# One DRAM table of expert rows, kept registers and seven in-place slots for the expert tiles of a two-layer transformer kernel

### Which function is being tuned?

```python
# x: (16, 128, 256), ctx_1024: (16, 128, 256)
x = x + L0_xattn(kv=ctx_1024, q=layernorm(x))
x = x + L0_ffn(layernorm(x))       # self attention, then the experts
x = x + L1_xattn(layernorm(x), ctx_1024, ctx_1024)
x = x + L1_ffn(layernorm(x))       # weighted sum of 8 of 32 adapters

# inside L0_ffn, for the rows xr (2048, 256) after attention and norm
logits = xr @ moe_gate_w + moe_gate_b
top_v, top_i = top_k(logits, 2)
wts = softmax(top_v, axis=-1)
chosen = max(top_i, axis=-1)
# expert e of 8: W1[e] (256, 512), W2[e] (512, 256)
hh = gelu(layernorm(xr @ W1 + B1, G, Bt), approximate=False)
out_e = (hh @ W2 + B2) * res_scale + xr
moe = out_chosen * sum(wts, axis=-1, keepdims=True)
```

### What does the change do?

- A DRAM tensor `table` is written once, early: for each expert and each of 128 partitions, the row of b1, the row of b2, scale and shift of the norm, and the result scale. A tile then takes one transfer from it where it took four.
- SyncE keeps the register with a tile's place from load to store, and TensorE keeps the one with its expert from `t_rows` to `t_out`.
- The tile's tensors are laid over one another (the result over its input, the transposed input over the hidden rows, the activated hidden rows in place), and seven slots stand where five stood. A slot is loaded again when its store has landed.
- `c_sum` moves from GpSimd (five short operations) to VectorE (four).
- The padding at the end of the values goes: keys lie behind values in each block's piece.
- In the planner SyncE's steps cost more than they did, the adapter loads come behind the first seven tile loads, and the third attention's scores wait no more for all keys. `G_LATE` is 16, so that its branch for late blocks is never taken.

```diff
-OWN, XSLOTS, CSLOTS, GSLOTS = 5, 5, 4, 5
+OWN, XSLOTS, CSLOTS, GSLOTS = 5, 7, 4, 5
+EROW = F + D + 2 * FC + 1
+G_LATE = 16
...
+    s.add(sp("table", 0), 1.4, begin=150.0)
-    for k in range(K_ADAPT):
-        s.add(sp("m_load", k), 1.2, dve("m_add", k - HALF) if k >= HALF else dve("r_count", 0), dve("ids", 0))
...
-        s.line(t, [("sp", "t_load", 1.6), ("pe", "t_rows", 0.23), ("act", "t_rows", 0.39), ("pe", "t_hid", T_HID), ("dve", "t_hid", 0.72),
+        s.line(t, [("sp", "t_load", 2.4), ("pe", "t_rows", 0.45), ("act", "t_rows", 0.39), ("pe", "t_hid", T_HID), ("dve", "t_hid", 0.72),
-                   ("sp", "t_store", 0.9)], *scattered, dve("r_count", 0))
+                   ("sp", "t_store", 0.45)], *scattered, dve("r_count", 0))
-            s.wait(sp("t_load", t), dve("t_out", u))
-            s.wait(dve("t_hid", t), sp("t_store", u))
+            s.wait(sp("t_load", t), sp("t_store", u))
+    for k in range(K_ADAPT):
+        s.add(sp("m_load", k), 2.0, dve("m_add", k - HALF) if k >= HALF else sp("t_load", XSLOTS - 1), dve("ids", 0))
-        s.wait(pe("scores", b, 2), *[dve("g_k", k) for k in range(B)])
-        s.wait(act("cross", b, 2), *[pe("g_kT", k) for k in range(B)], *[pe("g_v", k) for k in range(B)])
+        s.wait(act("cross", b, 2), *[pe(name, k) for k in range(G_LATE) for name in ("g_v", "g_k", "g_kT")])
...
-        (xe, xeT, hid, hT, b1_row, b2_row) = map(list, zip(*[carve(a, [ROW, D, F, F, F, D]) for a in own_arenas]))
-        ye = [h[:, 0:D] for h in hid]
+        (xe, hid, e_row) = map(list, zip(*[carve(all_own[:, v * XSIZE:(v + 1) * XSIZE], [ROW, F, EROW]) for v in range(XSLOTS)]))
+        xeT, hT, ye = [h[:, 0:D] for h in hid], hid, [x[:, 0:D] for x in xe]
...
+                elif name == "table":
+                    for at_n, n, src in ((0, F, "b1"), (F, D, "b2"), (F + D + 2 * FC, 1, "res_scale")):
+                        sp.dma_start(table[:, :, at_n:at_n + n], t[src].rearrange("(e a n) -> e a n", e=E, a=1).broadcast_to([E, P, n]),
+                                     allow_slow_non_contiguous=n == 1).then_inc(table_made, 16)
+                    for n in range(2):
+                        sp.dma_start(table[:, :, F + D + n * FC:F + D + (n + 1) * FC].rearrange("e p c -> p e c"), t["ln_gb"][:, n, :, :]).then_inc(table_made, 16)
...
                 elif name == "t_load":
-                    s.after("dve", "t_out", b - XSLOTS)
-                    n = sp.value_load(tblock_i[0:1, b:b + 1], min_val=0, max_val=BLOCKS - 1)
-                    sp.dma_start(xe[v], sorted_x[bass.ds(n * P, P), :]).then_inc(tile_in[v], 16)
+                    s.loaded(tile_stored[v], 16 * (b // XSLOTS))
+                    place[v] = sp.value_load(tblock_i[0:1, b:b + 1], min_val=0, max_val=BLOCKS - 1)
+                    sp.dma_start(xe[v], sorted_x[bass.ds(place[v] * P, P), :]).then_inc(tile_in[v], 16)
                     e = sp.value_load(texp_i[0:1, b:b + 1], min_val=0, max_val=E - 1)
-                    sp.dma_start(b1_row[v], t["b1"][bass.ds(e * F, F)].rearrange("(a n) -> a n", a=1).broadcast_to([P, F])).then_inc(tile_rows[v], 16)
-                    sp.dma_start(ecol[v][:, :, :], t["ln_gb"][:, :, bass.ds(e, 1), :].rearrange("p a o c -> p a (o c)")).then_inc(tile_rows[v], 16)
-                    sp.dma_start(rs[v][:, :], t["res_scale"][bass.ds(e, 1)].rearrange("(a n) -> a n", a=1).broadcast_to([P, 1])).then_inc(tile_rows[v], 16)
-                    sp.dma_start(b2_row[v], t["b2"][bass.ds(e * D, D)].rearrange("(a n) -> a n", a=1).broadcast_to([P, D])).then_inc(tile_rows[v], 16)
+                    sp.dma_start(e_row[v], table[bass.ds(e, 1), :, :].rearrange("o p n -> p (o n)")).then_inc(tile_rows[v], 16)
                 elif name == "t_store":
-                    n = sp.value_load(tblock_i[0:1, b:b + 1], min_val=0, max_val=BLOCKS - 1)
-                    sp.dma_start(sorted_x[bass.ds(n * P, P), 0:D], ye[v]).then_inc(tile_stored[v], 16)
+                    sp.dma_start(sorted_x[bass.ds(place[v] * P, P), 0:D], ye[v]).then_inc(tile_stored[v], 16)
...
                 elif name == "t_rows":
+                    expert[v] = pe.value_load(texp_i[0:1, b:b + 1], min_val=0, max_val=E - 1)
...
+                elif name == "c_sum":
+                    own.mark(dve.tensor_scalar(one, egap[:, b:b + 1], 1.0, None, ALU.add))
+                    own.join()
+                    own.mark(dve.reciprocal(inv, one))
+                    own.join()
+                    own.mark(dve.scalar_tensor_tensor(out=x1[u][:, D:D + 1], in0=egap[:, b:b + 1], scalar=inv, in1=inv, op0=ALU.mult, op1=ALU.add))
+                    own.join()
+                    s.end(dve.tensor_scalar(x1[u][:, D + 1:D + 2], x1[u][:, D:D + 1], 1.0, None, ALU.add))
```

More of the change, by code:

```diff
@@ L139, in all_steps @@
     for k in range(ZEROS):
-        s.add(sp("zero", k), 0.1, begin=24.0 + 1.9 * k)
+        s.add(sp("zero", k), 0.33, begin=24.0 + 1.9 * k)
     for k in range(E):
-        s.add(sp("w_up", k), 0.1, sp("zero", ZEROS - 1), begin=84.0 + 4 * k)
+        s.add(sp("w_up", k), 0.33, sp("zero", ZEROS - 1), begin=84.0 + 4 * k)
     for k in range(E):
-        s.add(sp("w_down", k), 0.1, sp("zero", ZEROS - 1), begin=120.0 + 4 * k)
-    s.add(sp("rows", 0), 0.5, begin=24.0)
+        s.add(sp("w_down", k), 0.33, sp("zero", ZEROS - 1), begin=120.0 + 4 * k)
+    s.add(sp("rows", 0), 2.2, begin=24.0)
+    s.add(sp("table", 0), 1.4, begin=150.0)
     s.add(dve("ids", 0), 0.9, sp("rows", 0), begin=60.0)
@@ L164, in all_steps @@
         s.add(pool("b_bias", b), 0.8, dve("b_norm", b), sp("rows", 0))
-        s.add(sp("keep_x", b), 0.1, pool("b_bias", b))
+        s.add(sp("keep_x", b), 0.33, pool("b_bias", b))
         s.line(b, [("pe", "b_k", 0.87), ("act", "b_k", 0.8)], act("b_T", b))
@@ L174, in all_steps @@
                    ("pool", "c_scatter", 1.05)], act("mix", b, 1))
-        s.line(b, [("act", "c_sum", 0.22), ("pool", "c_sum", 1.3)], dve("c_route", b))
-        s.wait(pool("c_scatter", b), pool("c_sum", b), *[sp("zero", k) for k in range(ZEROS)])
-        s.wait(act("c_sum", b), pe("c_out", b))
+        s.line(b, [("act", "c_sum", 0.22), ("dve", "c_sum", 0.85)], dve("c_route", b))
+        s.wait(pool("c_scatter", b), dve("c_sum", b), *[sp("zero", k) for k in range(ZEROS)])
+        s.wait(dve("c_sum", b), pe("c_out", b))
     for b in range(B):
@@ L191, in all_steps @@
     s.line(0, [("pe", "r_count", 0.3), ("dve", "r_count", 4.0)], *routed)
-    for k in range(K_ADAPT):
-        s.add(sp("m_load", k), 1.2, dve("m_add", k - HALF) if k >= HALF else dve("r_count", 0), dve("ids", 0))
-        s.add(dve("m_add", k), 0.75, sp("m_load", k), *[dve("m_add", k - 1)][:k])
-    s.line(0, [("pe", "m_row", 0.5), ("dve", "m_row", 0.45)], dve("m_add", K_ADAPT - 1))
     for k in W2_LATE:
         s.wait(sp("w_down", k), *[pool("c_scatter", b) for b in range(B) if b % SLOTS == OWN], *[sp("keep_x", b) for b in range(B) if b % SLOTS == OWN], *[sp("keep_c", b) for b in range(B) if b % SLOTS == OWN])
[L198 to L201, removed]
+    s.add(sp("w_kv3", 0), 0.33, *[pe("a_kv", b) for b in range(B)])
+    s.add(sp("w_q3", 0), 0.33, *[pe("a_q", b) for b in range(B)])
+    s.add(sp("w_o3", 0), 1.0, *[pe("b_res", b) for b in range(B)], pe("w_fold", 0))
+    s.add(sp("r_o3", 0), 0.33, *[pool("a_bias", b) for b in range(B)])
     for t in range(TILES):
-        s.line(t, [("sp", "t_load", 1.6), ("pe", "t_rows", 0.23), ("act", "t_rows", 0.39), ("pe", "t_hid", T_HID), ("dve", "t_hid", 0.72),
+        s.line(t, [("sp", "t_load", 2.4), ("pe", "t_rows", 0.45), ("act", "t_rows", 0.39), ("pe", "t_hid", T_HID), ("dve", "t_hid", 0.72),
                    ("dve", "t_stat", 1.25), ("pool", "t_rstd", 0.85), ("act", "t_norm", 0.83), ("pe", "t_hT", 0.45), ("act", "t_gelu", 1.5),
                    ("pe", "t_out", T_OUT), ("dve", "t_out", 0.5), ("dve", "t_stat2", 0.95), ("pool", "t_rstd2", 0.9), ("act", "t_norm2", 0.42),
-                   ("sp", "t_store", 0.9)], *scattered, dve("r_count", 0))
+                   ("sp", "t_store", 0.45)], *scattered, dve("r_count", 0))
         s.line(t, [("act", "t_weigh", 0.45), ("pool", "t_bias", 1.8)], act("t_rows", t))
@@ L210, in all_steps @@
         s.wait(pe("t_out", t), *[sp("w_down", k) for k in range(E)])
-        s.wait(sp("t_load", t), *[sp("keep_x", b) for b in range(B)], *[sp("keep_c", b) for b in range(B)])
+        s.wait(sp("t_load", t), sp("table", 0), *[sp("keep_x", b) for b in range(B)], *[sp("keep_c", b) for b in range(B)])
         u = t - XSLOTS
         if u >= 0:
-            s.wait(sp("t_load", t), dve("t_out", u))
-            s.wait(dve("t_hid", t), sp("t_store", u))
+            s.wait(sp("t_load", t), sp("t_store", u))
+    for k in range(K_ADAPT):
+        s.add(sp("m_load", k), 2.0, dve("m_add", k - HALF) if k >= HALF else sp("t_load", XSLOTS - 1), dve("ids", 0))
+        s.add(dve("m_add", k), 0.75, sp("m_load", k), *[dve("m_add", k - 1)][:k])
```

(99 more changed lines are left out.)

20 lines of the change are left out of this document (10 added, 10 removed).

### Where does the old version spend its time?

One profiled execution on the slowest core, in us unless ns is written; L12 is line 12 of the kernel. 1 busy time (PEld: TensorE's weight loads), 2 busy tenths in 40 slices (PEclk: granted clock), 3 DMA queues, 4 the chain that ended last, 5 costly groups with the idle time before them and its releaser, 6 DMA issues.

```text
span 717.0 us, 20474 instructions
## 1 busy us (share of the span) xinstructions
PE 625.4 (87%) x7944; PEld 475.0 (66%) x7944; DVE 433.8 (61%) x1245; ACT 370.5 (52%) x835; POOL 295.8 (41%) x728
## 2 busy tenths in 40 slices
PE   3999999999899999999885787798964799998987
PEld 3877777888777777788763355565653476766665
DVE  2635656687734564567895364557635876688543
ACT  1654465554455546555222464565683455755553
POOL 5244323245621221213732364455538875444222
PEclk9999999999999999999999799999995899999999
DMA  6999843500110100100243444344321111110000
GB/s 190 300 313 295 274 164 125 165 9 32 60 46 25 60 10 17 31 2 10 75 159 113 129 126 120 106 130 110 104 87 52 35 33 39 32 60 3 9 24 30
DMA packets 70463, 66.45 MB, mean 93 GB/s; under 512 B 16856, under 2 KB 63328, under 8 KB 70368
## 3 DMA queue, kind: packets, MB, share of 16 engines
q1 hardware_dynamic: 67872, 60.63, 27.7%
q0 software_dynamic: 1536, 4.33, 1.9%
q10 hardware_dynamic: 960, 0.20, 0.1%
HBM read 37.65 MB, written 27.29 MB: 91 GB/s over the span
## 4 chain that ended last, share of the span: by engine, by line
PE 44%; SPq 7%; ACT 7%; DVE 6%; issue 5%; POOL 2%; DMA 2%; POOLq 0%; DVEq 0%
PE ps L877 11%; PE ps L869 5%; PE ps L946 5%; PE ps L1081 4%; ACT pts L1145 4%; PE ps L927 4%; PE ps L884 4%; PE ps L959 4%; PE ps L1070 3%; PE ps L905 2%; PE ps L942 1%; SPq L724 1%; DMA arenas<-sorted_x 1%; SPq L720 1%; SPq L725 1%
## 5 line engine op out<-in xcount | busy, mean ns | idle before, releaser
L1292 DVE TENSOR_REDUCE negmax<-ps 128x16 f32<-128x2048 f32 x48 | 109.9, 2289 | 61.7 <-PE ps L927 61.7
L1145 ACT ACTIVATE pts<-ps 128x1024 f32<-128x1024 f32 x96 | 93.1, 1021 | 58.5 <-PE ps L946 58.1
L869 PE MATMUL ps<-ident,arenas 128*128 128x128 f32 x452 | 77.0, 283 | 36.1 <-DMA arenas<-sorted_x 17.1
L869 PEld LDWEIGHTS ps<-ident,arenas 128*128 128x128 f32 x452 | 54.0, 144 | 58.4 <-issue 21.1
L774 POOL CAST parts<-negmax 128x16 bf16<-128x16 f32 x48 | 10.5, 218 | 140.1 <-DVE negmax L1292 133.4
L758 POOL TENSOR_TENSOR rstd<-mv,minus_half 128x1 f32<-128x1 f32 x64 | 36.6, 572 | 72.2 <-DVE mv L1258 71.2
L1081 PE MATMUL ps<-w,arenas 128*128 x176 | 46.4, 414 | 7.5 <-ACT arenas L1197 2.3
L1081 PEld LDWEIGHTS ps<-w,arenas 128*128 128x128 f32 x176 | 34.7, 204 | 18.5 <-issue 13.8
L1070 PE MATMUL ps<-w,arenas 128*128 x88 | 44.9, 641 | 1.3 <-ACT arenas L1197 0.8
L946 PE MATMUL ps<-arenas 32*128 32x128 f32 x960 | 44.6, 302 | 0.0
L942 PE MATMUL ps<-maxT,sel 32*128 32x128 bf16 x768 | 44.3, 218 | 0.0
(11 more groups left out here) (333 smaller groups left out, 1539.8 us busy)
## 6 DMA issues: line engine op xcount, KB each, us to landing
sorted_x<-zeros SPq DMA_DIRECT2D x29, 528.0 KB, 5.9
w<-in_w SPq DMA_DIRECT2D x16, 512.0 KB, 4.8
arenas<-in_b SPq DMA_DIRECT2D x22, 256.0 KB, 2.7
arenas<-sorted_x SPq DMA_DIRECT2D x22, 132.0 KB, 2.1
arenas<-in_b SPq DMA_DIRECT2D x22, 128.0 KB, 3.1
sorted_x<-arenas SPq DMA_DIRECT2D x22, 128.0 KB, 2.0
c_in<-in_ctx SPq DMA_DIRECT2D x16, 128.0 KB, 2.7
pts<-cT_keep SPq DMA_DIRECT2D x16, 128.0 KB, 2.4
```

The source lines that it names most:

```text
L869: last = pe.transpose(dst[:, n * P:(n + 1) * P], x, ident[:, :])
L1145: ins = act.activation(pts[n % 2][:, k * 8 * P:(k + 1) * 8 * P].rearrange("p (a k) -> p a k", a=2), x_all4[:, 2 * k:2 * k + 2, :], ACT.Exp ...
L1292: s.end(dve.tensor_reduce(negmax[n % 2][:, :, :], x_all4.rearrange("p r (g k) -> p r g k", g=4), AX.X, ALU.max, negate=True))
```

### How fast was the old version?

| what | value |
|---|---|
| time, median of 3 runs | 721.28 us (718.1 to 722.26) |
| the profiled execution's own time | 719.43 us |
| its span in the profile | 717.0 us |
| TensorE (PE) busy | 625.4 us, 87% |
| VectorE (DVE) busy | 433.8 us, 61% |
| ScalarE (ACT) busy | 370.5 us, 52% |
| GpSimd (POOL) busy | 295.8 us, 41% |
| mean granted TensorE clock | 0.964 |

### What did the forecast say?

The prediction took SyncE's issuing of transfers to bound the expert tile stage, afterwards TensorE's own work. 721.3 - 17.1 - 3 = about 701 us, taken as 703 us for a less fitting order; range 692 to 716 us.

### Did it help?

Run time went down by 5.0%.

The kernel after takes 685.22 us (683.25 to 686.21, 4 runs) against 721.77 us (718.1 to 722.71, 4 runs) for the kernel before beside it: ratio 0.950, 95% interval 0.946 to 0.954.

What follows compares the result with a forecast made beforehand.

Steps and rivals of the forecast that it cites:

- 17.1 us of waits: Expert tile stage: TensorE's waits for tiles' rows that had not landed, 17.1 of its 30.5 us idle, expected to be won.
- 3 us of clock: Expert tile stage: denser work may hold TensorE's clock nearer 1, worth up to 8.6 us, of which 3 us counted.
- nothing for its start: Start of the tile stage: no term in the sum; later adapter loads were said to bring little.
- 2 us off for a worse order: Whole kernel: 703 us taken instead of about 701 us, for a new order that fits less well.
- That SyncE bounds the stage, and that the table frees it: Tile stage: SyncE's issuing takes 117 us for 22 tiles; with the table 62 us, so SyncE stops being the limit.
- the 2.3 us that had been estimated: SyncE's queue, one tile's load with the table: two transfers, each behind a register load, 2.3 us.
- the 0.5 us: SyncE's queue, a tile's store without its register load: estimated at 0.5 us.
- the forecast's 1.14 us: SyncE's queue before the change: a store with its register load, taken as 475.02 - 473.88 = 1.14 us.
- most of the rest kept: Tile stage: most of TensorE's idle time beyond the 17.1 us stays, hanging on ScalarE and VectorE in the tiles' chains.
- That adapter loads behind the first tiles bring little: Before the tile stage: adapter loads behind the first seven tiles bring little; the last scatter is waited for anyway.
- That seven slots let more tiles run side by side: Tile stage: seven slots let more tiles run side by side; no separate size given.
- That the drain behind the tiles stays: Drain from 535 to 564 us, TensorE busy 12.71 of 29 us: expected to stay.

### Why the forecast had the right cause and half the size

**Main cause.** SyncE's time for issuing the expert tiles' transfers bounded the tile stage, and reading a tile's constants from the table in one transfer instead of four took that bound away. With the table alone in the kernel before, every order unchanged, the kernel took 698.7 us instead of 721.8 us (23.1 us of the 36.5 us). With the four transfers put back into the kernel after, nothing else changed, it took 710.7 us instead of 685.2 us (25.5 us). The second cause is the planner's new costs together with the later adapter loads: with these alone the kernel took 713.6 us, 8.2 us won. If the two add up, they make 31.3 of the 36.5 us; seven slots, kept registers and the small sums on VectorE were not run alone.

**What failed.** The forecast took 17.1 us of waits and 3 us of clock in the tile stage, nothing for its start and 2 us off for a worse order. The stage gave 26.0 us. The start, put at nothing, gave 8.2 us, and the runs show no cost of the new order.

- *That SyncE bounds the stage, and that the table frees it*: right. A load went from 4.15 to 2.2 us of the queue, near the 2.3 us that had been estimated. A store went from 1.12 us to 0.44 us behind the issue ahead of it, near the 0.5 us; the forecast's 1.14 us was the step from a store to the next load, nearly the same length. The transfers themselves were no faster: with the table alone, a tile's rows took 2.1 us (median) from issue to landing, as before. The Trainium skill, Perfetto Trace Analysis, "What 'DMA-bound' means", lists the sequencer that issues the transfers as a limit of its own beside the DMA engines. The trace agrees: the DMA engines were busy 0.41 of the stage before and 0.48 in the shorter one after. The page recognises it by a track that is solid with DMA slices; here the slices of a load add up to 2.1 of its 4.15 us, the rest being the gaps of the register loads and between the transfers.
- *That 17.1 us of TensorE's 30.5 us idle would be won and most of the rest kept*: mis-sized. The 17.1 us vanished, but 21.8 us were won and 8.7 us remained. With the table alone 131 - 113.28 = 17.7 us remained.
- *That the clock would give 3 of 8.6 us at most*: mis-sized. TensorE's granted clock in the stage went from 0.93 to 1.00. The 264 matmuls of the experts took 46.4 + 44.9 = 91.3 us before and 42.8 + 41.3 = 84.1 us after, 7.2 us less for the same work. With the table alone they took 42.4 + 43.3 = 85.7 us at a clock of 0.99. Part of the gain is hidden in the busy sum, since more of the third attention's projections now run in the stage (88 matmuls in 22.1 us against 65 in 17.6 us). The Trainium skill, Perfetto Trace Analysis, "Matmul Optimizations", says that the engine scales its power with its utilization and that matmuls should run back to back; here the gaps and the clock below 1.00 left together.
- *That adapter loads behind the first tiles bring little, since the last scatter is waited for after them anyway*: the reason failed, and with it the term of nothing for the start. Before, the last scatter had landed by 376.5 us and the first tile's load went out at 381.5 us; adapter loads had been issued from 372.8 to 379.4 us. After, it went out 1.5 us behind the landing, 3.5 us less. The scatter itself also landed 2.6 us after its issue instead of 4.0 us. But that the later place shortens the whole kernel is not shown: with the loads allowed at once in the kernel after, and the planner ordering anew, the first load started 2.7 us later, the stage was 5.4 us shorter, and the kernel took 681.9 us, no longer than the 685.2 us.
- *That the new order would cost up to 2 us*: this failed too. The last scatter was issued 3.3 us earlier, and 2.2 us earlier with the planner's costs and the later adapter loads alone. How much of that the order made is open, since with the table alone, every order unchanged, it was issued 1.65 us earlier as well. The move of the small sums (`c_sum`) to VectorE wasn't run on its own.
- *That seven slots let more tiles run side by side*: right, with a price that the forecast did not see. With five slots in the new layout the kernel took 698.3 us, 13.1 us more than with seven, and the same as the old layout with five slots and the table alone (698.7 us). The stage lasted 138.3 us, against 130.2 us with the table alone and 127.1 us with seven slots. In the new layout a slot holds its result in place and can be loaded again only when the store has landed. Loads waited 7.9 us on landings with five slots and 7.2 us with seven, so these waits are not what seven slots save; TensorE's wait for ScalarE's hidden rows grew from 3.5 to 8.6 us. That the seven slots largely pay for the results in place is likely but not shown, as the kernels compared have different orders.
- *That the drain behind the tiles stays*: right. TensorE is busy 13.24 of 29 us there, against 12.71 before, and 1.4 us of the gain was given back behind the last store.

The terms: forecast 17.1 + 3 = 20.1 us less 2 us. Measured in the spans: 26.0 us in the stage (21.8 us of TensorE's idle time and 4.2 us of its busy time) and 8.2 us of earlier start, less 1.4 us.

### What carries over to other kernels?

Look at the distance between successive issues in a queue, not at the lengths of its slices: the gaps between them were half of the 4.15 us a tile here. Where a queue seems to wait only briefly for something, ask what it did just before: here the last scatter had landed 5.0 us before the first load, and the queue had spent that time on other issues and steps. Work moved out of a loop has to be placed: writing the table held the same queue for 25 to 29 us. In a stretch where nothing urgent stood behind it the first tile load came no later (380.2 against 381.5 us); a few issues earlier the kernel was 26 us slower (724.6 against 698.7 us).

### What was unexpected of the hardware?

- The five transfers that write the table hold SyncE's queue for 24.8 us when written early, alone in the kernel before (27.6 us in the kernel after, from 129.4 to 157.0 us). The 4 KB of single result scales, in 1,024 pieces of 4 bytes, take 9.4 us of issue, as long as both 16 KB transfers of scale and shift together:

```profile
129.36 8.49 SPq L705 DMA_DIRECT2D table<-in_b  x2
137.89 9.45 SPq L705 DMA_DIRECT2D table<-in_res_scale  x1
147.39 9.59 SPq L708 DMA_DIRECT2D table<-in_ln_gb  x2
```

- Reading 388.5 KB from the table in one transfer took 3.3 us (median) from issue to landing, where the 256 KB row of b1 alone had taken 2.7 us and the 128 KB row of b2 3.1 us. The bytes of a tile's constants stayed the same; what fell are the issues, and with them the packets of the stage, from 24,663 to 13,005 (all transfers).
- The last scatter takes longer where adapter loads are issued right behind it: 4.0 us from issue to landing in the kernel before, 3.9 us with the table alone, 3.3 us in the kernel after with the adapter loads ahead of the tiles, against 2.6 us in the kernel after and 2.7 us in the kernel before with the adapter loads later. The reason wasn't looked for in a run.
